# Attention scores from three products of rounded query and key parts, and a subtraction handed from VectorE to GpSimd

**Trace summary.** The page is one execution under the profiler, slowest core; times in us unless marked ns, Lnnn a source line. Parts: engine busy times, 40 slices in busy tenths (PEclk is TensorE's granted clock), DMA queues, the critical chain, the costliest instruction groups (busy, mean ns, idle before and its releaser), DMA issues. The chain is left out here.

```text
span 4616.5 us, 94772 instructions
## 1 busy us (share of the span) xinstructions
PE 4319.5 (94%) x28214; PEld 3308.5 (72%) x28214; DVE 3325.4 (72%) x7728; ACT 3201.3 (69%) x6955; POOL 1820.3 (39%) x2790
## 2 busy tenths in 40 slices
PE   3579999999999999999999969999999999999997
PEld 3457777777777777777777758887888788778877
DVE  6647777777777777777777757777777877787761
ACT  3457777777777777777777757676766677767752
POOL 1117776777767776777677730000000000000000
PEclk8679999999999999999999989999999999999999
DMA  4460000000000000000000000000000000000006
GB/s 120 121 189 24 20 23 21 24 18 24 21 22 23 20 23 21 24 19 23 22 22 23 20 26 0 0 0 19 0 0 0 19 0 0 0 1 0 0 30 190
DMA packets 205990, 132.93 MB, mean 29 GB/s; under 512 B 22257, under 2 KB 193121, under 8 KB 205921
## 3 DMA queue, kind: packets, MB, share of 16 engines
q1 hardware_dynamic: 196304, 129.79, 9.8%
q10 hardware_dynamic: 9616, 2.31, 0.3%
HBM read 80.41 MB, written 51.64 MB: 29 GB/s over the span
## 5 line engine op out<-in xcount | busy, mean ns | idle before, releaser
L1057 DVE TENSOR_REDUCE at_nmax<-psum 128x2 f32<-128x256 f32 (+1 forms) x1024 | 562.9, 550 | 514.4 <-PE psum L1321 514.4
L1319 PE MATMUL psum<-at_qk 128*128 128x256 f32 (+1 forms) x2048 | 913.0, 527 | 6.6 <-ACT at_prob L1169 0.3
L1178 ACT ACTIVATE at_high<-psum 128x256 f16<-128x256 f32 (+1 forms) x1024 | 513.1, 501 | 369.4 <-PE psum L1336 369.4
L1722 DVE TENSOR_TENSOR mo_h_low<-mo_h,mo_h_high 128x1024 fp32r<-128x1024 f32 x512 | 628.4, 1227 | 191.9 <-ACT mo_h_high L1632 181.9
L1169 ACT ACTIVATE at_prob<-psum,at_nmax 128x128 f32<-128x128 f32 (+1 forms) x2048 | 752.2, 427 | 1.7 <-DVE at_nmax L1057 1.6
L1630 ACT ACTIVATE mo_h<-psum,mo_bias 128x512 f32<-128x512 f32 x1024 | 682.4, 700 | 82.9 <-PE psum L1897 50.6
L1604 POOL TENSOR_TENSOR mo_fresh_mv<-mo_fresh_var,mo_minus_half 128x4 f32<-128x4 f32 x63 | 63.6, 1009 | 1558.1 <-DVE mo_fresh_var L1771 1558.0
L1065 DVE SCALAR_TENSOR_TENSOR at_low<-psum,at_high 128x256 f16<-128x256 f32 (+1 forms) x1024 | 567.5, 554 | 90.9 <-ACT at_high L1178 43.8
L1336 PEld LDWEIGHTS psum<-eye,at_prob 128*128 128x128 f32 x3072 | 367.6, 141 | 229.6 <-issue 126.9
L1336 PE MATMUL psum<-eye,at_prob 128*128 128x128 f32 x3072 | 502.8, 273 | 0.0
L1639 ACT ACTIVATE mo_yT<-psum,mo_b 128x512 f32<-128x512 f32 x256 | 176.8, 690 | 403.7 <-PE psum L1906 400.2
(11 more groups left out here) (241 smaller groups left out, 10131.8 us busy)
## 6 DMA issues: line engine op xcount, KB each, us to landing
d_o<-at_o SPq DMA_DIRECT2D x128, 128.0 KB, 1.9
fi_o<-d_o SPq DMA_DIRECT2D x16, 1024.0 KB, 5.9
d_vs<-se_vals SPq DMA_DIRECT2D x8, 1056.0 KB, 6.1
at_vsel<-d_vs SPq DMA_DIRECT2D x128, 66.0 KB, 1.8
at_qk<-d_kvT SPq DMA_DIRECT2D x64, 128.0 KB, 2.1
d_ks<-se_keysT SPq DMA_DIRECT2D x8, 768.0 KB, 6.4
at_ksel<-d_ks SPq DMA_DIRECT2D x128, 48.0 KB, 1.7
tk_x<-x SPq DMA_DIRECT2D x8, 512.0 KB, 5.4
```

Source lines behind the costliest of these rows:

```text
L1057: nc.vector.tensor_reduce(nmax[:, u, :], S[u % 2][:, 0:2 * unit_keys(u)].rearrange("p (a k) -> p a k", a=2), AX.X, ALU.max, negate=True).t ...
L1178: nc.scalar.activation(high[:, u % 2, 0:n], PT[u % 2][:, 0:n], ACT.Copy, scale=WEIGHT_SCALE).then_inc(high_ready, 1)
L1319: nc.tensor.matmul(out, qk[:, h, t * P:(t + 1) * P], qk[:, base:base + h + 2:h + 1, 0:n], start=True, stop=False)
L1722: nc.vector.tensor_tensor(hs[1][:, e % 2, tiles], h[:, tiles], hs[0][:, e % 2, tiles], ALU.subtract).then_inc(h_low[k], 1)
```

**Timings so far.**

| what | value |
|---|---|
| time, median of 3 runs | 4614.74 us (4612.84 to 4618.07) |
| profiled execution, its own time | 4618.3 us |
| its span | 4616.5 us |
| granted TensorE clock, mean | 0.97 |
| busy in the span: PE, DVE, ACT, POOL | 94%, 72%, 69%, 39% |
| busy from 1000 to 1600 us: PE, DVE, ACT, POOL | 589.69, 445.17, 461.10, 428.56 us |
| granted TensorE clock from 1000 to 1600 us | 1.00 |
| ScalarE copy of 128x256 from PSUM in that stretch (L1178, one record) | 0.40 us |

**Task.**

```python
q = concat([q_nope, rope(q_rope)])                       # 32 + 64 per head
k1 = concat([k_nope, broadcast(rope(k_rope) / N_HEAD)])  # from a latent of 32
ks, vs = keys and values of the 32 tokens with the highest scores x @ w_imp
kw = concat([kw_nope, rope(kw_rope)])                    # window keys
a1 = attn(q, k1, v1, causal=True)
a2 = attn(q, ks, vs, causal=False)
a3 = attn(q, kw, vw, causal=True)
out = (g[:, 0] * a1 + g[:, 1] * a2 + g[:, 2] * a3) @ w_proj
return x + out + moe(xn)
```

**Patch.** The queries and keys are kept as two parts, each written as float32r: the rounded number and what is left of it. ScalarE's copy of a turned head now writes the rounded part, and a second copy ahead of it keeps the whole query for the chosen keys; VectorE subtracts to get the rest, from PSUM, and its completion frees the bank. The scores are the sum of three products (high by high, high by low, low by high). The shared latent keys, so far loaded by a transfer, are split by VectorE twice for each batch. GpSimd takes over the subtraction of the maximum from the chosen-key scores. The semaphores of the stages ahead are cleared and freed, with a barrier, before the attention stage.

```diff
@@ -78,7 +78,8 @@
 def setup(nc, a, st, ctx):
     def sem(name):
-        return ctx.enter_context(nc.semaphore(name))
+        st.sems.append(nc.alloc_semaphore(name))
+        return st.sems[-1]
     tmp = ExitStack()
...
@@ -823,7 +827,8 @@
     latT = sb("at_latT", [P, T])
     nq_parts = [sb(f"at_nq_{k}", [QL, T], F32R) for k in ("high", "low")]
     xn_parts = [sb(f"at_xn_{k}", [P, T], F32R) for k in ("high", "low")]
-    qk = sb("at_qk", [P, QUAD + 2 * STEP, T])
+    qk = [sb(f"at_qk_{k}", [P, QUAD + 2 * STEP, T], F32R) for k in ("high", "low")]
+    q_whole = sb("at_q_whole", [HD, QUAD, T])
     ksel = sb("at_ksel", [HD, QUAD * KEEP])
     vsel = sb("at_vsel", [P, QUAD * VW])
     vals = sb("at_vals", [P, 2, HALVES * 2 * QUAD, OW], BF16)
@@ -859,7 +864,8 @@
     nq_in = sem("at_nq_in")
     tok_in = sem("at_tok_in")
-    shared_in = [sem(f"at_shared_in{s}") for s in range(2)]
+    shared_high = sem("at_shared_high")
+    shared_ready = [sem(f"at_shared_ready{s}") for s in range(2)]
     in_split = sem("at_in_split")
     ksel_in = sem("at_ksel_in")
     vsel_in = sem("at_vsel_in")
@@ -878,6 +884,7 @@
     k_turned = sem("at_k_rotated")
     q_roped = sem("at_q_roped")
     k_roped = sem("at_k_roped")
+    heads_high = sem("at_heads_high")
     heads_ready = sem("at_heads_ready")
     v_high = sem("at_v_high")
     v_rested = sem("at_v_rested")
@@ -943,10 +950,6 @@
                 sp.dma_start(xnT[:], st.d_xnT[ds(b, 1)].rearrange("b c n -> c (b n)")).then_inc(tok_in, 16)
                 sp.dma_start(latT[:], st.d_kvT[ds(b, 1)].rearrange("b c n -> c (b n)")).then_inc(tok_in, 16)
-            def load_shared(b, s):
-                sp.dma_start(qk[:, SHARED + STEP * s, :], st.d_kvT[ds(b, 1)].rearrange("b c n -> c (b n)"))\
-                    .then_inc(shared_in[s], 16)
-
             def load_ksel(q):
                 sp.dma_start(ksel[:], st.d_ks[ds(q, 1)].rearrange("o p n -> p (o n)")).then_inc(ksel_in, 16)
@@ -970,15 +973,10 @@
                 if not last:
                     sp.wait_ge(av2_done, i + 1)
                     load_vsel(i + 1)
-                if renew:
-                    sp.wait_ge(s_ps, UNITS * (i + 1))
-                    load_shared(b + 1, g % 2)
                 if not (isinstance(i, int) and i == 0):
                     store(i - 1)
             load_inputs(0)
-            load_shared(0, 0)
-            load_shared(0, 1)
             load_ksel(0)
             load_vsel(0)
             sp.dma_start(st.state[:], st.d_xn.rearrange("t p c -> p t c")).then_inc(state_in, 16)
@@ -1029,12 +1027,19 @@
                 pool.wait_ge(combined, 3 * q + 3)
                 nc.gpsimd.tensor_tensor(o[:], part13[:], pv[:, :, 1, :], ALU.add).then_inc(o_ready, 1)
+            def chosen_off(i):
+
+                pool.wait_ge(max2_ready, i + 1)
+                wait(pool, p2_ready, i)
+                nc.gpsimd.tensor_tensor(off2[:], s2[:], bcast(max2[:], KEEP), ALU.subtract).then_inc(off2_ready, 1)
+
             def body(i, b, g, last):
                 s = g % 2
                 if not last:
                     rope_k(i + 1, 1)
                     rope_q(i + 1, 0)
                     rope_q(i + 1, 1)
+                chosen_off(i)
                 if not (isinstance(i, int) and i == 0):
                     combine(i - 1, 1 - s)
                 if not last:
@@ -1108,14 +1113,29 @@
                 dve.wait_ge(in_split, 4 * b + 3)
                 nc.vector.tensor_tensor(nq_parts[1][:], nqT[:], nq_parts[0][:], ALU.subtract).then_inc(in_split, 1)
-            def chosen_off(i):
+            def split_shared(b, s):
+
+                wait(dve, s_ps, UNITS * (QUADS * b - 1 + s) if isinstance(b, int) else UNITS * QUADS * b - UNITS * (1 - s))
+                dve.wait_ge(tok_in, 32 * (b + 1))
+                slot = SHARED + STEP * s
+                nc.vector.tensor_copy(qk[0][:, slot, :], latT[:]).then_inc(shared_high, 1)
+                dve.wait_ge(shared_high, 2 * b + s + 1)
+                nc.vector.tensor_tensor(qk[1][:, slot, :], latT[:], qk[0][:, slot, :],
+                                        ALU.subtract).then_inc(shared_ready[s], 1)
+
+            def head_low(q, s, h):
+
+                dve.wait_ge(heads_high, QUAD * q + h + 1)
+                pair = slice(h, h + SHARED + STEP * s + 2, SHARED + STEP * s + 1)
+                nc.vector.tensor_tensor(qk[1][:, pair, :], HM[h].rearrange("p (a n) -> p a n", a=2), qk[0][:, pair, :],
+                                        ALU.subtract).then_inc(heads_ready, 1)
+
+            def chosen_turned(i):
                 dve.wait_ge(s2_ps, i + 1)
+                wait(dve, off2_ready, i)
                 nc.vector.transpose(s2[:].rearrange("p n k -> p (n k)"), M[1][:, 0:T]).then_inc(s2_turned, 1)
                 dve.wait_ge(s2_turned, i + 1)
                 nc.vector.reduce_max(max2[:], s2[:], axis=AX.X).then_inc(max2_ready, 1)
-                dve.wait_ge(max2_ready, i + 1)
-                wait(dve, p2_ready, i)
-                nc.vector.tensor_tensor(off2[:], s2[:], bcast(max2[:], KEEP), ALU.subtract).then_inc(off2_ready, 1)
             def chosen_back(i):
@@ -1138,11 +1158,15 @@
                     if g == 2 and more(i) and u == 6:
                         split_nq(b + 1)
                     if u == 3:
-                        chosen_off(i)
+                        chosen_turned(i)
                     if u == 2 and not last:
                         rest(i + 1, 1 - s)
                     if u == 5:
                         chosen_back(i)
+                    if u >= 4 and not last:
+                        head_low(i + 1, 1 - s, u - 4)
+                    if u == 7 and g >= 2 and more(i):
+                        split_shared(b + 1, g % 2)
                     if u == 1 and not (isinstance(i, int) and i == 0):
                         shares(i - 1, 1 - s, b - 1 if g == 0 else b)
@@ -1151,7 +1175,11 @@
             nc.vector.memset(vals[:, :, :, VW + VD:3 * VW:VW], 0.0).then_inc(init, 1)
             split_xn(0)
             split_nq(0)
+            split_shared(0, 0)
+            split_shared(0, 1)
             rest(0, 0)
+            for h in range(QUAD):
+                head_low(0, 0, h)
             unit_max(0, 0, 0)
             unit_max(0, 0, 1)
             quads(dve, body)
@@ -1190,9 +1218,10 @@
             def head(q, s, h):
                 act.wait_ge(heads_ps, QUAD * q + h + 1)
-                step = SHARED + STEP * s + 1
-                nc.scalar.activation(qk[:, h:h + step + 1:step, :], HM[h].rearrange("p (a n) -> p a n", a=2),
-                                     ACT.Copy).then_inc(heads_ready, 1)
+                pair = slice(h, h + SHARED + STEP * s + 2, SHARED + STEP * s + 1)
+                nc.scalar.activation(q_whole[:, h, :], HM[h][0:HD, 0:T], ACT.Copy)
+                nc.scalar.activation(qk[0][:, pair, :], HM[h].rearrange("p (a n) -> p a n", a=2),
+                                     ACT.Copy).then_inc(heads_high, 1)
             def values(q, s):
                 act.wait_ge(v_ps, q + 1)
@@ -1312,12 +1341,13 @@
                 if t == 0:
                     pe.wait_ge(heads_ready, QUAD * i + h + 1)
                 if u == 0:
-                    pe.wait_ge(shared_in[s], 16 * (i // QUADS + 1))
+                    pe.wait_ge(shared_ready[s], i // QUADS + 1)
                 wait(pe, p_ready, UNITS * i + u - 1)
                 out = S[u % 2][:, 0:2 * n].rearrange("p (a k) -> p a k", a=2)
                 base = SHARED + STEP * s
-                nc.tensor.matmul(out, qk[:, h, t * P:(t + 1) * P], qk[:, base:base + h + 2:h + 1, 0:n], start=True,
-                                 stop=False)
+                for j, k in ((0, 0), (0, 1), (1, 0)):
+                    nc.tensor.matmul(out, qk[j][:, h, t * P:(t + 1) * P], qk[k][:, base:base + h + 2:h + 1, 0:n],
+                                     start=(j == 0 and k == 0), stop=False)
                 nc.tensor.matmul(out[:, :, n - P:n], st.eye16[:],
                                  st.causal[:].unsqueeze(1).to_broadcast([P, 2, P]), start=False,
                                  stop=True).then_inc(s_ps, 1)
@@ -1326,7 +1356,7 @@
                 for h in range(QUAD):
                     last = nc.tensor.matmul(M[1][h * KEEP:(h + 1) * KEEP, 0:T], ksel[:, h * KEEP:(h + 1) * KEEP],
-                                            qk[0:HD, h, :], start=True, stop=True)
+                                            q_whole[:, h, :], start=True, stop=True)
                 return last
             def turn(i, u):
@@ -1370,6 +1400,7 @@
                         values(q, c)
                     if u == 2:
                         pe.wait_ge(ksel_in, 16 * (i + 1))
+                        pe.wait_ge(heads_high, QUAD * (i + 1))
                         if last:
                             pe.wait_ge(heads_ready, QUAD * (i + 1))
                         else:
@@ -2098,6 +2129,7 @@
         def dram(name, shape):
```

(3 more changed lines are left out.)

**Predicted.** It took a loop of GpSimd rotations, heads through one PSUM bank and window keys, as long as TensorE's work, as the bound; 3.7 us added less 2.7 slack left 1.0 us a group, 128 us: 4,740 us, 4,560 to 4,880.

**After the run.** The kernel now needs 7.8% more time.

| what | before | after |
|---|---|---|
| time, median | 4615.84 us (4612.84 to 4618.07) | 4975.18 us (4971.81 to 4977.24) |
| ratio to before, 95% interval | | 1.0778 (1.0760 to 1.0797) |
| span of the profiled execution | 4616.5 us | 4970.0 us |
| granted TensorE clock, mean | 0.97 | 0.94 |
| TensorE busy, 1000 to 1600 us | 589.69 us | 520.47 us |

The account below looks back on a forecast made before the run.

Parts of the forecast that it names:

- Which loop sets the time: Attention stage: besides TensorE, a loop of GpSimd rotations (9.4 us) and shared bank plus window keys (8.96) fills 18.4 us.
- What three products save: Scores on TensorE: wide unit saves 0.25 us, narrow one 0 to 0.2, together 1.0 to 1.8 us a group.
- The slack in the loop: Heads through the shared bank: 3.7 us added a group, perhaps 2.7 absorbed by slack, 1.0 us a group left.
- The clock: TensorE in the attention stage: busy 98% of the time; the prediction gave no term for a changed clock.
- GpSimd's subtraction fits its idle time: GpSimd in each group of four heads: the subtraction it takes over fits its 4.71 us of idle time.

**Why the prediction had the direction and not the size.**

The prediction said 4,740 us in a range of 4,560 to 4,880; the kernel takes 4975.18. It forecast 125 us of loss and there are 359.

**The main cause.** The copies and the subtraction that the change puts between one head and the next lengthen a loop that already set the time, and TensorE's idling in that loop costs it its clock. With those links alone on the kernel before (one extra ScalarE copy and one VectorE subtraction for each head, float32 scores, no hand-over) the kernel took 4869.57 us against 4616.70: 253 us, with the granted clock at 1.00. The changed kernel with the subtraction of the maximum back on VectorE took 4870.30 us, the same. With that subtraction handed to GpSimd it takes 4975.18, 105 us more, most of it because the clock falls in three groups of four instead of one. Counted by the clock, with TensorE kept busy by useless transposes while it waited, the changed kernel took 4832.30 us: 143 us of the 359 came back with the clock at 1.00, and the rest is a longer loop at the full clock.

**Which loop sets the time: right.** The prediction held that TensorE, busy for 98% of the stage, was not the only limit, that a loop of rotations on GpSimd, heads through one PSUM bank and the next window keys was as long, and that the change lengthens it. TensorE's busy time fell from 589.69 to 520.47 us of 600 while the stage grew, and the parts of the loop add up to the growth: from head 0 to head 1 +0.46 us, head 1 to head 2 +1.27, head 2 to window keys +0.67, window keys to rotation +0.25, rotations +0.15, 2.80 us together; 128 groups of that are 358 us.

**What three products save: slightly too much, and worth little.** The prediction had 1.0 to 1.8 us of TensorE's work a group. A wide unit (512 columns of keys) went from 0.94 to 0.78 us up to its mask, a narrow one (256) from 0.51 to 0.44, four of each a group: 0.92 us. The narrow one, in the timeline before and then after:

```profile
1203.28 0.68 PE L1319 MATMUL psum<-at_qk 128*128 128x256 f32 x2
1203.79 0.27 PE L1321 MATMUL psum<-causal,eye 128*128 128x256 bf16 x1
```

```profile
1214.13 0.36 PE L1349 MATMUL psum<-at_qk_high 128*128 128x256 f32 x1
...
1214.57 0.28 PE L1351 MATMUL psum<-causal,eye 128*128 128x256 bf16 x1
```

The later two products start 0.12 and 0.23 us apart for 256 and 512 columns; the first takes longer to hand over to the second. The Trainium skill, page "FP8 and Floating Point Precision", section "TensorE Precision Notes", says that true FP32 takes four passes through the array; the trace agrees in order, 0.94 us for 512 columns against 0.23 for a rounded product. How little this is worth, the kernel before with the links alone suggests: it has float32 scores and its group takes 20.47 us, and the changed one with TensorE kept busy 20.17, with the hand-over in it.

**The slack in the loop: the step that failed, first half.** The prediction let 2.7 of the 3.7 us that were added vanish in waits that were already there. With the clock held at 1.00 the group still grew by 1.64 us (20.17 against 18.53), not 1.0. The links had about the size forecast, 1.1 us a head: 0.99 and 1.07. What they found was less. The kernel before, ScalarE's exponential of the chosen-key scores, its copies of heads 0 and 1, and the turning of head 2:

```profile
1209.56 0.42 ACT L1217 ACTIVATE at_prob<-at_off 128x256 f32<-128x256 f32 x1 [0.65 <-DVE at_off L1118]
1209.88 0.58 ACT L1194 ACTIVATE at_qk<-psum 128x512 f32<-128x512 f32 x1
...
1211.34 0.62 ACT L1194 ACTIVATE at_qk<-psum 128x512 f32<-128x512 f32 x1
...
1212.01 0.33 PE L1304 MATMUL psum<-eye,at_q_tok 128*128 128x128 f32 x1
```

From head 0 to head 1 the copy came 2.16 us after the turning (1207.72), behind that exponential in ScalarE's order; it is this time ahead of the copy that the prediction took for slack, and the new links stand behind the copy. After the change the first copy started 0.53 us sooner (1.64 against 2.17 us on average), so links of 0.99 us (0.26 by which the second copy starts later, and 0.78 instead of 0.05 from its end to head 1) cost only 0.46. With the links alone on the kernel before, the copy started as late as before (2.16 us) and head 1 paid the whole 0.99. Head 1 to head 2 had next to nothing to give: its 1.49 us were transposes and copy, and the copy of head 1 ends 0.05 us ahead of head 2. There links of 1.07 us cost 0.90 in three groups of four. In the fourth they cost 2.38, for VectorE splits the next inputs ahead of its subtraction. Slack read at one link of a chain was spent on all of them.

**The clock: the step that was missing.** TensorE, busy for 98% of the stage, ran at 1.00 in the kernel before, and the prediction carried this rate over without a word into a stage in which TensorE waits. Busy for 0.92 and 1.19 us of two successive slices of 2 us, it went to 0.50 of its clock, 1.2 GHz, in the stretch in which its own work, not the bank, was next in the loop: 4.4 to 4.6 us from head 2 to the window keys instead of 2.94. In that group the two waits ahead of it were 1.08 and 0.81 us. With sixteen useless transposes a group in these waits the clock was 1.00 throughout, and head 2 to the window keys took 2.93 us. The Trainium skill, page "TensorE: Matmul & The Clock Gate", section "HAM oscillation — how this bites in real kernels", describes a kernel in which TensorE waits for transfers, some 3 to 5 us, between bursts and begins the next one at the lower clock each time; the trace agrees that the clock falls behind waits (0.50 in the slice after them), but here none of the 57 waits for the subtraction was longer than 2.3 us, and it does not fall each time.

**GpSimd's subtraction fits its idle time: right and beside the point.** GpSimd was idle for 4.71 us a group and its new operation takes 0.62. But its later work of the group moved, one operation met VectorE's cast of the next inputs, and that cast took 1,092 ns instead of 283 in the group of each batch that makes it. The Trainium skill, page "SBUF — State Buffer", section "SBUF: two separate sides", has GpSimd and some of VectorE's operations share a port pair as an exclusive lock, where the one that starts first keeps it for its whole instruction and the other waits; the trace agrees: the cast ends at 1151.86, 0.15 us after GpSimd's operation (1150.62 and 1.09 long). That is 0.8 us in one group of four. The rest of the 105 us is the clock, less 0.54 us a batch that the hand-over saves from head 0 to head 1. Why the clock falls in three groups of four with the hand-over and in one without stays open: the waits for the subtraction are alike on average, 1.07 and 1.04 us, and only the longest differs, 2.3 and 1.5 us. The lengths of the waits alone don't decide it: two groups of each batch of the changed kernel have the same 3.15 us from head 0 to head 1 and 2.40 from head 1 to head 2, and one of them lost its clock (4.55 us from head 2 to the window keys) while the other kept it (2.94). With the links alone on the kernel before the waits were 1.06 us on average and the clock stayed at 1.00; its float32 products are longer, and whether that is why, no run tested.

**Added work as such.** About half of the loss comes from where the work stands, and not from its amount. With more ScalarE work than the change itself and the same VectorE operations, but the bank freed by ScalarE alone, the kernel took 4801.17 us, 174 us less. It stays slower than before by 4%, 1.43 us a group: 0.49 from head 1 to head 2 and 0.50 from the window keys to the rotation, where ScalarE's longer copies stand in the loop, 0.45 of longer rotations on GpSimd, and 0.12 from head 2 to the window keys, less 0.12 from head 0 to head 1. How much of the loss is left with the added work wholly outside the loop, no run shows: with heads 0 and 2 in one bank and 1 and 3 in the other the kernel took 4863.03 us, but TensorE's wait for the subtraction had only moved, to the product of the chosen values (29 times, 33.0 us in 600). That the extra copy is a link by itself shows in the kernel without it (its chosen-key scores leave out the rest of the query): 4850.08 us, 125 us less, and 1.43 us from the window keys to the rotation against 1.64 with it.

**What to carry to other kernels.**

An engine at 98% can share the limit with a loop through a buffer; look for the release that comes just before the engine needs it, since an added link is paid there almost in full (0.90 of 1.07 us here). Give each link its own slack, read at that link, and don't let one pool of idle time pay for all. Where a change makes a saturated TensorE wait, price its remaining work at the lower clock as well, and test it by giving it useless work in the wait.

**What the runs showed of the hardware.**

Adding work made a kernel faster: sixteen transposes of the identity a group, 4832.30 us instead of 4975.18, because the granted clock stayed at 1.00. The clock was lost without a long pause, in one group behind waits of 1.08 and 0.81 us with work between them. Operations with two inputs in SBUF on VectorE varied in length beside GpSimd's work: the subtraction of 128x512 took 682 ns with one input in PSUM, and 786 on average, up to 1.31 us in single records, with both in SBUF.
